# Mamba's scan units across the loop boundary: eight of sixteen in place of four as the head of the third stage, with a new order of steps

## The chip, the cores and the metric

The kernel runs on one core of a Trainium2 chip. The metric is the device time of one execution in microseconds (us); less is better. The core's engines are TensorE (PE, with its weight loads as PEld), VectorE (DVE), ScalarE (ACT), GpSimd (POOL) and SyncE (SP), which here issues all the DMAs. They run side by side, each through its own list of instructions in order, and wait for each other by semaphores.

## The reference, cut to what matters

For each of 32 sequences of 256 tokens by 256 features the reference computes a decoder of two layers in float32, each sublayer followed by a layer norm:

```python
x = _layernorm(x + _L0_attn_ref(x, ...))           # causal attention, 16 heads
x = _layernorm(x + _L0_xattn_ref(x, ctx, ctx, ...)) # mLSTM against the context
x = _layernorm(x + _L0_ffn_ref(x, ...))            # 16 gated columns, the best one is kept
x = _layernorm(x + _L1_attn_ref(x, ...))           # mamba: selective scan over the tokens
x = _layernorm(x + _L1_xattn_ref(ctx, ctx, x, mask, ...)) # cross attention, 16 heads
x = _layernorm(x + _L1_ffn_ref(x, ...))            # attention among the 128 best tokens
```

The part that the change moves is mamba's scan, over 512 inner channels with 16 states each:

```python
dA = jnp.exp(dt_t[..., None] * A[None])
dBx = dt_t[..., None] * B_t[:, None, :] * x_t[..., None]
h = dA * h + dBx
y_t = jnp.sum(h * C_t[:, None, :], axis=-1)
```

The sequences do not depend on each other.

## The kernel before, in words

**Stages and bodies.** The work on one sequence is cut into three stages: FIRST (the steps `attn0_*`, `mlstm_*`, `ffn0_*`, the first layer), SECOND (mamba's projections, convolution and the first scan units) and THIRD (the last scan units, mamba's output, `xattn_*` and `moe_*`). One body does FIRST for sequence b, SECOND for b-1 and THIRD for b-2. There are 34 bodies: FIRST alone, FIRST and SECOND, then a loop of 30 bodies with all three, then SECOND and THIRD, then THIRD alone. Between two bodies is a turn (`turn`, line 1689 on): all engines drain and report, SP waits for the loads and the store that are still under way, clears the semaphores (L399) and lets the engines go.

**Scan units.** The scan is cut into 16 units: four channel groups (ct) of 128 channels by four state groups (ng), u = 4 ct + ng. A unit is one tile of 128 partitions by 4 x 256 values and has five steps: `mamba_m{u}` (DVE, L1338) multiplies dt x by B into the buffer `hs`; `mamba_u{u}` is the exponential of dt A on ACT (L1022, four instructions) and the scan on DVE (L1345); `mamba_c{u}` (DVE, L1351) multiplies by C; `mamba_s{u}` (PE, L652) adds up the states into the PSUM tile `ybank`. After four units `mamba_y{ct}` (DVE, L1360, L1363) takes `ybank` and gates it. The buffers `hs` and `dA` are two deep by the count k of units in the body, so m of the k-th unit waits for the sum s of unit k-2, and the exponential of the k-th for the scan of unit k-2.

**CUT.** The units below `CUT` are in SECOND, the others in THIRD, so that they are the head of the next body. `nth` gives a unit's count in the body and `rest` the number of units carried over:

```python
def nth(steps, u):
    return u - CUT if u >= CUT else u + rest(steps)
def rest(steps):
    return NU - CUT if "mamba_out" in steps else 0
```

**What SECOND needs from the units that were carried over.** The arena `second` is shared. `mamba_x` on ACT (L847, the copy to `mT`) lies on `dxR` and so waits for all carried m's; `mamba_xi` on ACT (L989 and L847) writes `hs` and `xp` and waits for their exponentials and their sums; `mamba_z` waits for their `y`. Then come `mamba_z`, `mamba_conv`, `mamba_bc`, `mamba_dt` and `mamba_sp`. `mamba_bc` stores B and C to DRAM and loads them back broadcast to all partitions (SP, L1644, L1649), `mamba_sp` does the same with dt and dt x (L1656, L1619: 16 loads of 128 KB, for ct 0 and 1). `mamba_m0` waits for these. At `mamba_y0` and `mamba_y1` SP waits for the scans of that ct and loads dt and dt x of ct 2 and ct 3 into the same two buffers (L1619, eight loads of 128 KB each); the turn waits until they have landed.

**Order.** All engines go through one list of steps written out by hand, `ORDER`, and each does of it what is its own, in that order; `part` picks the steps of the stages that a body has. The PSUM banks for matmul results (`bank`, seven of 512 columns) are given out by `Ring` in the order of the list: a fill waits until the bank's last reader has released it. A step that waits holds back all that is behind it on its engine.

**Other steps that the prediction speaks of.** `attn0_x` transposes the input on PE (L414), ACT copies it out (L847), and `attn0_q`, `attn0_k` (L423), `attn0_v` (L447) project it. `attn0_s{p}` is two heads' scores on PE (L458, L463), their maxima on DVE (L1181, L1182) and exponentials on ACT (L886, L887); `attn0_t{p}` transposes them (L474 to L476); `attn0_o{j}` weights the values (L493). `xattn_s{u}` is the like for the cross attention (L682, L687, L1392, L1051), `xattn_t{u}` (L697) its transposes. `ffn0_in` and `ffn0_c0` to `ffn0_c3` are Gelus of projections on ACT (L959, L964); behind `ffn0_c3` the kernel loads ACT's table for logarithm and exponential by hand (L968). `ffn0_top` (L970 on for ACT, L1264 on for DVE) makes the gates' softmax and the one-hot of the best column, which POOL widens (L1515) and the products `ffn0_m0` to `ffn0_m3` on PE (L616) wait for.

Of the kernel before, what the change touches and what calls it, by code (L numbers as in the profile page):

```python
# [15 lines left out]
B_ROW, C_ROW, DT_ROW = 0, 32, 64  # L16
CAP = T // 2
NBANK = 7
CUT = 12
LOG_EXP = "natural_log_exp_and_others"  # L20
MASKED = -float(2 ** 126)

# [65 lines left out]
def units(a, b):  # L88

    return [s for u in range(a, b + 2) for s in  # L90
            ([f"mamba_s{u - 2}"] if u - 2 >= a else []) + ([f"mamba_m{u}"] if u < b else [])
            + ([f"mamba_c{u - 1}"] if a <= u - 1 < b else []) + ([f"mamba_u{u}"] if u < b else [])
            + ([f"mamba_y{(u - 2) // NP}"] if u - 2 >= a and (u - 2) % NP == NP - 1 else [])]


SECOND = (["mamba_x", "mamba_xi", "mamba_z", "mamba_conv", "mamba_bc", "mamba_dt", "mamba_sp"] + units(0, CUT))
THIRD = (units(CUT, NU) + ["mamba_out", "mamba_ln", "xattn_c", "xattn_x", "xattn_kv", "xattn_q", "xattn_s0"]
         + [s for g in range(8) for s in ([f"xattn_s{g + 1}"] if g < 7 else [])
# [5 lines left out]
WITH = {"aTB": "aTA", "mKB": "mKA", "xTB": "xTA"}  # L104

ORDER = """
    mamba_m12 attn0_x mamba_m13 mamba_u12 mamba_u13 mamba_c12 mamba_c13 mamba_m14 mamba_m15 mamba_u14 mamba_u15
    mamba_x attn0_q mamba_c14 mamba_c15 attn0_k mamba_s12 mamba_s13 attn0_v mamba_xi mamba_y3 attn0_s0 mamba_s14
    mamba_s15 attn0_s1 mamba_z mamba_conv mamba_out mamba_ln xattn_c mamba_bc attn0_t0 mamba_dt attn0_s2 mamba_sp
    xattn_x attn0_t1 mlstm_c xattn_kv attn0_t2 attn0_s3 attn0_s4 xattn_q attn0_o0 attn0_t3 attn0_t4 attn0_s5  # L110
    attn0_s6 xattn_s0 xattn_s1 attn0_s7 mamba_m0 mamba_m1 attn0_t5 mamba_u0 mamba_c0 attn0_t6 attn0_t7 attn0_o1
    mamba_u1 xattn_t0 attn0_o2 attn0_o3 xattn_t1 mamba_s0 xattn_s2 xattn_s3 mamba_m2 mamba_c1 attn0_out mamba_u2
    xattn_t2 xattn_t3 attn0_ln xattn_s4 xattn_s5 mlstm_x mamba_s1 mamba_c2 mamba_m3 mamba_m4 mamba_u3 xattn_o0
    mamba_s2 mamba_c3 mamba_u4 xattn_t4 xattn_t5 xattn_s6 xattn_s7 mamba_c4 mlstm_gates mamba_m5 mamba_y0
    mlstm_scans mamba_u5 mamba_s3 mamba_s4 xattn_t6 xattn_t7 mamba_m6 mamba_c5 mlstm_acol mlstm_ebc mamba_u6
    mlstm_p0 mamba_m7 mlstm_p1 mamba_u7 mamba_s5 mlstm_p2 mlstm_p3 mlstm_o0 mlstm_o1 mamba_c6 xattn_o1 mlstm_mean
    mamba_c7 xattn_out mlstm_var mlstm_hn xattn_ln mlstm_ln moe_gate ffn0_x mamba_s6 mamba_s7 mamba_m8 mamba_m9
    moe_rank mamba_u8 mamba_u9 ffn0_in ffn0_c0 ffn0_c1 ffn0_c2 ffn0_c3 ffn0_gate mamba_c8 moe_pick ffn0_top moe_qkv
    moe_s0 moe_s1 moe_s2 moe_t0 mamba_y1 moe_s3 mamba_s8 mamba_c9 moe_t1 ffn0_m0 ffn0_m1 ffn0_m2 mamba_m10 ffn0_m3
    mamba_s9 moe_t2 moe_t3 mamba_m11 mamba_u10 mamba_c10 mamba_u11 moe_o0 moe_o1 mamba_c11 ffn0_out moe_out moe_y  # L120
    mamba_s10 moe_ln ffn0_ln mamba_y2 ffn0_res mamba_s11
""".split()
assert sorted(ORDER) == sorted(FIRST + SECOND + THIRD)

# [1 line left out]
# [9 lines that stand above are left out]
# [6 lines left out]
def build(nc, a, out):  # L141
# [3 lines left out]
    with ctx:  # L145
# [178 lines left out]
        def sig(name):  # L324
            if name not in signals:
                signals[name] = sem(name)
                assert signals[name].num == last_sem[0] + 1 or not signals, name
                last_sem[0] = signals[name].num
            return signals[name]
# [71 lines left out]
        with nc.Block() as block:  # L401
# [424 lines left out]
            def _(act):  # L826
                A = act.activation

                def run(steps):
# [34 lines left out]
                    for s in steps:  # L864
# [149 lines left out]
                        elif s.startswith("mamba_u"):  # L1014
                            u = int(s[7:])
                            k, ct, ng = nth(steps, u), u // NP, u % NP
                            if ng == 0 and u < CUT:
                                act.wait_ge(sig(f"dt_loaded{ct % 2}"), 64 * (ct // 2 + 1))
# [116 lines left out]
            def _(dve):  # L1135
# [6 lines left out]
                def run(steps):  # L1142
# [31 lines left out]
                    for s in steps:  # L1174
# [154 lines left out]
                        elif s.startswith("mamba_m"):  # L1329
                            u = int(s[7:])  # L1330
                            k, ct, ng = nth(steps, u), u // NP, u % NP
                            if u == 0:
                                dve.wait_ge(sig("bc_loaded"), 128)
                            if ng == 0 and u < CUT:
                                dve.wait_ge(sig(f"dx_loaded{ct % 2}"), 64 * (ct // 2 + 1))
# [444 lines left out]
```

## Time and profile before

| | us |
|---|---|
| median of 3 runs | 6281.26 (6280.73 to 6282.14) |
| the profiled execution | 6280.03 |
| its span, first to last instruction | 6278.3 |
| PE busy in the span | 5297.7 (84%) |
| DVE busy | 4743.7 (76%) |
| ACT busy | 3819.5 (61%) |
| POOL busy | 222.6 (4%) |
| mean granted clock of PE | 0.852 |

Busy time is the union of an engine's instructions. A matmul's end is modelled, so a busy PE is not one at its peak. The granted clock is the share of PE's full clock, 2.4 GHz, that it was given; it knows two levels, 1.0 and 0.5 (1.2 GHz). The DMA engines are busy for 18.4% of the span.

### The profile page before, as it was taken

How to read it: one execution, taken by the hardware profiler on the slowest of the kernel's cores; microseconds unless marked ns; L12 is line 12 of the kernel's file. 1: busy time of each engine (PE TensorE's matmuls, PEld its weight loads, DVE VectorE, ACT ScalarE, POOL GpSimd, SP SyncE). 2: the span in 40 equal slices, each digit the busy share in tenths (PEclk: the TensorE clock that was granted, in tenths of full speed). 3: DMA queues.
4: the chain of work that ended last, by engine and by line, in shares of the span. 5: the costliest groups of instructions: out<-in, count | busy, mean ns of one | idle time of the engine just before them, and what ended most of it. 6: DMA issues, size and time to landing. Idle time of an engine off the chain costs nothing. (4 is left out here: it accounts for less than half of the span.)

```text
span 6278.3 us, 107209 instructions
## 1 busy us (share of the span) xinstructions
PE 5297.7 (84%) x40130; PEld 3699.7 (59%) x40130; DVE 4743.7 (76%) x7338; ACT 3819.5 (61%) x9223; POOL 222.6 (4%) x239
## 2 busy tenths in 40 slices
PE   5788888888888888888888888888888888888865
PEld 3556655666656566556566556566656566556543
DVE  2577787777787777787787787777787777777775
ACT  3466656666556666556666556666566666556653
POOL 0000000000000000000000000000000000000000
PEclk8689888889888889888888888898888888888877
DMA  2211212212212211212211112211112211112210
GB/s 66 58 49 50 55 34 58 60 46 55 54 35 56 61 46 48 56 40 56 61 46 48 50 45 56 60 47 48 48 48 56 61 47 48 48 48 56 60 45 7
DMA packets 150336, 316.72 MB, mean 50 GB/s; under 512 B 31008, under 2 KB 98744, under 8 KB 141648
## 3 DMA queue, kind: packets, MB, share of 16 engines
q1 hardware_dynamic: 149968, 310.84, 18.4%
q8 instruction: 350, 5.73, 0.4%
q14 instruction: 18, 0.15, 0.0%
HBM read 267.69 MB, written 42.99 MB: 49 GB/s over the span
## 5 line engine op out<-in xcount | busy, mean ns | idle before, releaser
L1345 DVE TENSOR_TENSOR_SCAN second<-second 128x1024 f32<-128x1024 f32 x512 | 1159.5, 2280 | 212.0 <-ACT second L1022 207.1
L1022 ACT ACTIVATE second<-second,anew 128x255 f32<-128x255 f32 x2048 | 861.0, 505 | 48.0 <-DVE second L1345 40.4
L1338 DVE TENSOR_TENSOR second<-second 128x1024 f32<-128x1024 f32 x512 | 612.3, 1217 | 98.9 <-PE ybank L652 65.5
L1351 DVE TENSOR_TENSOR second<-second 128x1024 f32<-128x1024 f32 x512 | 616.5, 1215 | 2.3
L1051 ACT ACTIVATE third<-bank,xnm 128x256 f32<-128x256 f32 x1024 | 394.5, 482 | 269.4 <-DVE xnm L1392 265.8
L652 PE MATMUL ybank<-second,sumi 128*32 128x256 f32 x4096 | 404.1, 482 | 157.2 <-DVE second L1360 119.4
L414 PE MATMUL bank<-ident,x 128*128 128x128 f32 x640 | 141.1, 373 | 358.1 <-SPq L399 245.4
L1392 DVE TENSOR_REDUCE xnm<-bank 128x4 f32<-128x1024 f32 x256 | 306.8, 1218 | 71.9 <-PE bank L687 71.9
L414 PEld LDWEIGHTS bank<-ident,x 128*128 128x128 f32 x640 | 100.4, 190 | 398.6 <-issue 256.4
L1181 DVE TENSOR_REDUCE nmx<-bank 128x2 f32<-128x512 f32 x256 | 175.7, 686 | 210.3 <-PE bank L463 207.7
L697 PE MATMUL bank<-ident,third 128*128 128x128 f32 x2048 | 315.4, 315 | 7.8 <-ACT third L1051 7.7
L697 PEld LDWEIGHTS bank<-ident,third 128*128 128x128 f32 x2048 | 274.9, 163 | 65.0 <-issue 50.2
L886 ACT ACTIVATE first<-bank,nmx 128x256 f32<-128x256 f32 x512 | 252.5, 493 | 93.9 <-DVE nmx L1182 93.9
L1060 ACT ACTIVATE third<-bank 128x1024 f32<-128x1024 f32 x256 | 252.8, 1013 | 82.1 <-PE bank L697 80.8
L687 PE MATMUL bank<-third 32*128 32x256 f32 x2048 | 292.2, 403 | 0.0
L652 PEld LDWEIGHTS ybank<-second,sumi 128*32 128x32 f32 x4096 | 111.9, 123 | 294.9 <-issue 211.0
L423 PE MATMUL bank<-xT,first 128*128 128x256 f32 x1024 | 260.3, 418 | 0.0
L687 PEld LDWEIGHTS bank<-third 32*128 32x128 f32 x2048 | 176.0, 185 | 122.8 <-issue 110.1
L423 PE MATMUL bank<-second,win 128*128 128x256 f32 x1024 | 236.7, 384 | 2.0 <-ACT second L847 2.0
L463 PE MATMUL bank<-first 32*128 32x256 f32 (+1 forms) x2048 | 237.4, 349 | 0.0
L432 PE MATMUL bank<-first 128*128 128x256 f32 x1024 | 234.2, 388 | 3.4 <-DVE first L1285 3.4
L423 PEld LDWEIGHTS bank<-xT,first 128*128 128x128 f32 x1024 | 215.0, 213 | 33.9
(289 smaller groups left out, 11627.3 us busy)
## 6 DMA issues: line engine op xcount, KB each, us to landing
second<-dt_rows SPq DMA_DIRECT2D x512, 128.0 KB, 3.0
second<-dx_rows SPq DMA_DIRECT2D x512, 128.0 KB, 3.5
first<-in_wproj SPq DMA_DIRECT2D x32, 1024.0 KB, 4.8
first<-in_wcols SPq DMA_DIRECT2D x32, 1024.0 KB, 5.4
second<-bc_rows SPq DMA_DIRECT2D x256, 128.0 KB, 3.0
dt_rows<-second SPq DMA_DIRECT2D x128, 128.0 KB, 2.4
dx_rows<-second SPq DMA_DIRECT2D x128, 128.0 KB, 2.4
x<-in_x SPq DMA_DIRECT2D x33, 256.0 KB, 2.8
```

The source lines that it names most:

```text
L423: last = mm(bk[:, m * n:(m + 1) * n], w[:, k, (m0 + m) * P:(m0 + m + 1) * P], src[:, k, 0:n], start=(k == 0), stop=(k == kt - 1))
L652: last = mm(ybank[32 * g:32 * g + 32, 0:T], sumi[:, :], hs[k % 2][:, g, :], start=(ng == 0), stop=(ng == NP - 1))
L687: last = mm(bk[:, m * T:(m + 1) * T], xqm[o:o + 32, m, j, qt * P:(qt + 1) * P], xkT[o:o + 32, j, :], start=False, stop=(m == 1), skip_grou ...
L697: last = pe.transpose(bk[:, m * P:(m + 1) * P], xpr[:, u % 2, m * T + k * P:m * T + (k + 1) * P], ident[:, :])
L886: A(d[:, (h + 1) * T:(h + 2) * T], bk[:, 0:T], ACT.Exp, bias=nmx[:, p % 2, h:h + 1])
L1022: last = A(dA[k % 2][:, g, 1:T], dtR[ct % 2][:, g, 1:T], ACT.Exp, scale=anew[:, 4 * ct + g, ng:ng + 1])
L1051: last = A(xpr[:, u % 2, (m0 + m) * T:(m0 + m + 1) * T], bk[:, m * T:(m + 1) * T], ACT.Exp, bias=xnm[:, u % 2, m0 + m:m0 + m + 1])
L1060: A(xpT[:, g % 2, :, :, qt * P:(qt + 1) * P], pair.rearrange("p k (m q) -> p k m q", m=4), ACT.Copy).then_inc(ring.free(f"xTA{u}"), 1)
L1338: TTn(hs[k % 2], dxR[ct % 2], brep[:, ng, :].unsqueeze(1).to_broadcast([P, 4, T]), ALU.mult).then_inc(sig("dBx_ready"), 1)
L1345: dve.tensor_tensor_scan(flat, dA[k % 2].rearrange("p g t -> p (g t)"), flat, 0.0, ALU.mult, ALU.add).then_inc(sig("scanned"), 1)
L1351: TTn(hs[k % 2], hs[k % 2], crep[:, u % NP, :].unsqueeze(1).to_broadcast([P, 4, T]), ALU.mult).then_inc(sig("hc_ready"), 1)
L1392: dve.tensor_reduce(xnm[:, u % 2, :], pair.rearrange("p b (m k) -> p (b m) k", m=2), AX.X, ALU.max, negate=True).then_inc(sig("xattn_max"), 1)
```

## The change

`CUT` goes from 12 to 8: the units 8 to 15, in place of 12 to 15, belong to THIRD and are done at the head of the next body. `nth` and `rest` follow by themselves. `ORDER` is a new list of the same 175 steps. Nothing else in the program changes.

```diff
--- before.py
+++ after.py
@@ -16,7 +16,7 @@
 B_ROW, C_ROW, DT_ROW = 0, 32, 64
 CAP = T // 2
 NBANK = 7
-CUT = 12
+CUT = 8
 LOG_EXP = "natural_log_exp_and_others"
 MASKED = -float(2 ** 126)
 
@@ -104,21 +104,21 @@
 WITH = {"aTB": "aTA", "mKB": "mKA", "xTB": "xTA"}
 
 ORDER = """
-    mamba_m12 attn0_x mamba_m13 mamba_u12 mamba_u13 mamba_c12 mamba_c13 mamba_m14 mamba_m15 mamba_u14 mamba_u15
-    mamba_x attn0_q mamba_c14 mamba_c15 attn0_k mamba_s12 mamba_s13 attn0_v mamba_xi mamba_y3 attn0_s0 mamba_s14
-    mamba_s15 attn0_s1 mamba_z mamba_conv mamba_out mamba_ln xattn_c mamba_bc attn0_t0 mamba_dt attn0_s2 mamba_sp
-    xattn_x attn0_t1 mlstm_c xattn_kv attn0_t2 attn0_s3 attn0_s4 xattn_q attn0_o0 attn0_t3 attn0_t4 attn0_s5
-    attn0_s6 xattn_s0 xattn_s1 attn0_s7 mamba_m0 mamba_m1 attn0_t5 mamba_u0 mamba_c0 attn0_t6 attn0_t7 attn0_o1
-    mamba_u1 xattn_t0 attn0_o2 attn0_o3 xattn_t1 mamba_s0 xattn_s2 xattn_s3 mamba_m2 mamba_c1 attn0_out mamba_u2
-    xattn_t2 xattn_t3 attn0_ln xattn_s4 xattn_s5 mlstm_x mamba_s1 mamba_c2 mamba_m3 mamba_m4 mamba_u3 xattn_o0
-    mamba_s2 mamba_c3 mamba_u4 xattn_t4 xattn_t5 xattn_s6 xattn_s7 mamba_c4 mlstm_gates mamba_m5 mamba_y0
-    mlstm_scans mamba_u5 mamba_s3 mamba_s4 xattn_t6 xattn_t7 mamba_m6 mamba_c5 mlstm_acol mlstm_ebc mamba_u6
-    mlstm_p0 mamba_m7 mlstm_p1 mamba_u7 mamba_s5 mlstm_p2 mlstm_p3 mlstm_o0 mlstm_o1 mamba_c6 xattn_o1 mlstm_mean
-    mamba_c7 xattn_out mlstm_var mlstm_hn xattn_ln mlstm_ln moe_gate ffn0_x mamba_s6 mamba_s7 mamba_m8 mamba_m9
-    moe_rank mamba_u8 mamba_u9 ffn0_in ffn0_c0 ffn0_c1 ffn0_c2 ffn0_c3 ffn0_gate mamba_c8 moe_pick ffn0_top moe_qkv
-    moe_s0 moe_s1 moe_s2 moe_t0 mamba_y1 moe_s3 mamba_s8 mamba_c9 moe_t1 ffn0_m0 ffn0_m1 ffn0_m2 mamba_m10 ffn0_m3
-    mamba_s9 moe_t2 moe_t3 mamba_m11 mamba_u10 mamba_c10 mamba_u11 moe_o0 moe_o1 mamba_c11 ffn0_out moe_out moe_y
-    mamba_s10 moe_ln ffn0_ln mamba_y2 ffn0_res mamba_s11
+    mamba_m8 mamba_m9 mamba_u8 mamba_u9 mamba_c8 mamba_c9 attn0_x attn0_q mamba_m10 mamba_s8 mamba_s9 mamba_m11
+    mamba_u10 mamba_u11 attn0_k attn0_s0 attn0_s1 mamba_c10 attn0_s2 mamba_c11 mamba_m12 mamba_m13 mamba_u12
+    mamba_u13 attn0_t0 mamba_s10 mamba_s11 attn0_v attn0_t1 attn0_s3 attn0_t2 mamba_y2 attn0_s4 attn0_s5 mamba_c12
+    mamba_c13 mamba_m14 mamba_m15 attn0_t3 mamba_u14 mamba_x attn0_o0 mamba_c14 mamba_u15 mamba_s12 mamba_s13
+    attn0_t4 attn0_t5 attn0_o1 mamba_c15 mamba_y3 mamba_xi attn0_s6 attn0_s7 mamba_s14 mamba_s15 mamba_z mlstm_c
+    mamba_conv mamba_out mamba_ln xattn_c attn0_o2 mamba_bc attn0_t6 attn0_t7 xattn_x mamba_dt xattn_q xattn_kv
+    mamba_sp attn0_o3 xattn_s0 xattn_s1 attn0_out xattn_t0 attn0_ln xattn_t1 xattn_s2 xattn_s3 mlstm_x xattn_s4
+    xattn_t2 xattn_s5 xattn_t3 xattn_s6 mamba_m0 mamba_m1 mamba_u0 mamba_u1 xattn_t4 xattn_t5 xattn_o0 xattn_s7
+    mamba_c0 mamba_c1 xattn_t6 mlstm_gates mamba_m2 mamba_s0 xattn_t7 mamba_m3 mamba_s1 mlstm_scans mamba_u2
+    xattn_o1 mamba_u3 mlstm_acol mlstm_p0 xattn_out mlstm_p1 xattn_ln mlstm_ebc moe_gate mlstm_p2 moe_rank mlstm_p3
+    mlstm_o0 moe_pick mlstm_o1 moe_qkv moe_s0 mlstm_mean moe_s1 moe_t0 mamba_c2 mamba_c3 mlstm_var moe_s2 moe_s3
+    mamba_s2 mamba_s3 moe_t1 mamba_y0 mlstm_hn moe_t2 mamba_m4 moe_t3 mlstm_ln moe_o0 moe_o1 mamba_m5 mamba_u4
+    mamba_u5 moe_out ffn0_x moe_y ffn0_in ffn0_c0 ffn0_gate mamba_c4 ffn0_top moe_ln ffn0_c1 ffn0_c2 ffn0_c3
+    mamba_s4 mamba_c5 ffn0_m0 ffn0_m1 ffn0_m2 ffn0_m3 mamba_m6 mamba_m7 mamba_u6 mamba_u7 mamba_c6 mamba_s5 ffn0_out
+    mamba_c7 ffn0_ln mamba_y1 ffn0_res mamba_s6 mamba_s7
 """.split()
 assert sorted(ORDER) == sorted(FIRST + SECOND + THIRD)
```

## Rows read from the trace of the kernel before

**Rows 1.** The page, its first line.

```profile
span 6278.3 us, 107209 instructions
```

**Rows 2.** Stretch, us; busy PE, PEld, DVE, ACT, POOL; PE clock; DMA; GB/s.

```profile
173.80:345.70 171.90, 127.17 (x742) 85.29 (x742) 102.11 (x148) 79.50 (x184) 5.12 (x5) 0.72 0.19 53
530.90:721.90 191.00, 165.88 (x1254) 116.66 (x1254) 148.28 (x229) 119.29 (x288) 6.63 (x6) 0.85 0.19 51
...
6012.60:6165.70 153.10, 94.58 (x660) 62.32 (x660) 110.82 (x137) 75.30 (x175) 1.94 (x3) 0.73 0.18 46
```

**Rows 3.** The same of that loop body, cut at the end of `xattn_s7`.

```profile
530.90:623.60 92.70, 89.28 (x673) 64.02 (x674) 70.33 (x90) 70.29 (x157) 1.95 (x3) 0.94 0.22 55
623.60:721.90 98.30, 76.59 (x582) 52.65 (x580) 77.95 (x140) 48.99 (x131) 4.68 (x3) 0.76 0.16 46
```

**Rows 4.** The same: ten us of it, and the last body's units.

```profile
631.00:641.00 10.00, 8.59 (x36) 5.81 (x38) 7.84 (x11) 5.30 (x12) 0.00 (x0) 0.50 0.25 84
...
6165.70:6186.20 20.50, 4.32 (x32) 0.81 (x32) 18.91 (x14) 6.69 (x16) 0.00 (x0) 0.50 0.04 13
```

**Rows 5.** DVE's groups in that body (busy us, mean ns | idle before).

```profile
L1345 DVE TENSOR_TENSOR_SCAN second<-second 128x1024 f32<-128x1024 f32 x16 | 36.2, 2280 | 6.8 <-ACT second L1022 6.7
...
L1351 DVE TENSOR_TENSOR second<-second 128x1024 f32<-128x1024 f32 x16 | 19.3, 1215 | 0.1
...
L1181 DVE TENSOR_REDUCE nmx<-bank 128x2 f32<-128x512 f32 x8 | 5.5, 689 | 6.4 <-PE bank L463 6.3
```

**Rows 6.** Timeline of its first half (start us, us, engine, line, operation).

```profile
531.66 2.36 DVE L1338 TENSOR_TENSOR second<-second 128x1024 f32<-128x1024 f32 x2 [0.90 <-SPq L399]
...
531.89 1.94 PE L414 MATMUL bank<-ident,x 128*128 128x128 f32 x8 [7.70 <-SPq L399]
...
533.02 0.60 ACT L847 ACTIVATE xT<-bank 128x512 f32<-128x512 f32 x1 [3.17 <-PE bank L414]
533.51 3.28 ACT L1022 ACTIVATE second<-second,anew 128x255 f32<-128x255 f32 x8
...
533.67 5.88 PE L423 MATMUL bank<-xT,wq 128*128 128x256 f32 x16
...
539.39 3.62 PE L423 MATMUL bank<-xT,wk 128*128 128x256 f32 x16
...
542.94 1.07 PE L652 MATMUL ybank<-second,sumi 128*32 128x256 f32 x16
...
550.93 0.49 PE L458 MATMUL bank<-triq,identb 128*128 128x384 bf16 x2
...
551.35 0.92 PE L463 MATMUL bank<-first 32*128 32x256 f32 x8
...
553.45 1.02 ACT L989 ACTIVATE second<-bank,convb,convw 128x256 f32<-128x256 f32 x2 [3.88 <-PE ybank L652]
...
591.59 2.35 DVE L1338 TENSOR_TENSOR second<-second 128x1024 f32<-128x1024 f32 x2
...
622.90 2.28 DVE L1345 TENSOR_TENSOR_SCAN second<-second 128x1024 f32<-128x1024 f32 x1
```

**Rows 7.** PE's groups in its first half, shapes kept apart.

```profile
L474 PE MATMUL bank<-ident,first 128*128 128x128 f32 x16 | 4.9, 307 | 1.1 <-ACT first L887 0.7 <-ACT third L1051 0.3
...
L493 PE MATMUL bank<-first 128*32 128x256 f32 x32 | 2.6, 387 | 0.0
```

**Rows 8.** Timeline of FIRST alone, around `ffn0_top`.

```profile
147.95 1.28 ACT L968 ACT_TABLE_LOAD   x1
149.25 0.23 ACT L971 ACTIVATE sm<-sm 128x32 f32<-128x32 f32 x1
...
153.54 1.89 PE L616 MATMUL bank<-identb,first 128*128 128x128 bf16 x16 [6.13 <-POOL first L1515]
```

**Rows 9.** SP's timeline, and the line of its loads, that body.

```profile
660.18 1.82 SPq L1619 DMA_DIRECT2D second<-dx_rows  x4
...
DMA to landing us min/median/max: 2.4/3.5/6.0
```

## The prediction, made before the changed kernel ran

> **What bounds the kernel now.** I read the page first, then the busy time of the engines cut at the turns between bodies, then one loop body as a timeline. The profiled execution has a span of 6278.3 us [rows 1] in a run of 6280.0 us, 1.2 us under the median of 6281.3; the sum below is made against 6280.0. The thirty loop bodies lie between 345.7 and 6012.6 us [rows 2], so one takes 188.9 us, and 0.2% of the run (12.6 us, about the least that a measurement can tell from no change) is 0.4 us a body. The body in rows 2 that takes 191.0 us is one of the longer ones; PE is busy for 165.9 of it, DVE for 148.3, ACT for 119.3. No engine is full: the order of the steps decides how much of each other's work they cover.
>
> Cut where PE ends the last score step of the cross attention (`xattn_s7`), the body has two halves of different kinds [rows 3]. In the first, 92.7 us, PE idles 3.4 us and DVE 22.4: it is **bound by PE**, at a granted clock of 0.94. In the second, 98.3 us, DVE idles 20.3 and PE 21.7: it is **bound by chains**, with DVE the fullest engine, and PE at 1.2 GHz for part of it, as in [rows 4].
>
> **The opening, now.** A scan unit costs DVE 1.18 (its m, half of the pair's 2.36 in [rows 6]) + 2.28 + 1.22 [rows 5] = 4.68 us. Before, four units stand ahead; their last sum on PE lets ACT copy `xi` 22.5 us after the clear, at 553.45 [rows 6], and the first `m0` starts at 591.59, 38.1 us later [rows 6]: this stretch is projections, convolution, `bc`, `dt`, `sp` and the two trips through DRAM, 24 loads of 128 KB among them.
>
> After, eight units stand ahead. `mamba_x` waits for all eight m's, `mamba_xi` for all eight sums, as their buffers overlay the units'. What DVE must do until the eighth sum: 8 x 4.68 = 37.4; six maxima of `attn0_s`, 0.69 [rows 5] and about 0.4 for the half as wide second one, 1.1 x 6 = 6.6 less overlaps, say 6.3; two weighted outputs, 0.8; the start, 0.8: 45.3 us. PE until there: two transposes of inputs 1.94, `attn0_q` 5.88, and `attn0_k` 3.62 with `attn0_v` and `mamba_xi` at the same price, 10.9 [rows 6]; eight sums at 1.07 for two, 4.3; eight score steps at 0.49 + 0.92 less the overlap, 1.3 each, 10.4 [rows 6]; six transposing steps at 4.9/8 and the two kinds of transposes that end behind it, 0.8 each, 4.8; two `attn0_o` at 2 x 2.6/4 = 1.3, 2.6 [rows 7]. That is 40.8. So the opening turns **from PE's to DVE's**. To it come waits, as `m` of unit k waits for the sum of unit k-2, which PE does only behind other steps. The one I can place: ACT does the exponentials of two units, 3.28 us together, ahead of the copy of x0T, which stood first, at 533.02 [rows 6]. `attn0_q`, 2.8 us after the clear before, so starts at 4.8 and ends at 10.7, and behind it `s8` at 11.2, while DVE is ready for `m10` at 0.8 + 2 x 4.68 less 0.2 of overlap, 10.0. It waits 1.2 us. `m12` behind `attn0_t0`, `m14` behind `attn0_t3` and `attn0_o0`, and `y3` behind two score steps: 1.8 us between them, bounded by 0 and by 4, as many as three such steps of PE last. The eighth sum is at 48.3 us.
>
> **The rest of the first half.** PE's list until the end of `xattn_s7` is the same as before but for one sum more, 0.5. Its idle time: 48.3 - 40.8 = 7.5 in the opening and 2 behind it (before: 1 at the start and 2.4 behind). 89.3 + 0.5 + 7.5 + 2 = 99.3, against 92.7: **6.6 us lost**. `m0` can start 38.1 us behind 48.3, at 86.4; the order comes to it at about 92, so the DRAM trips hide, with 5 us to spare.
>
> **The second half.** By its start DVE has done eight units and m and u of two more, 37.4 + 6.9 = 44.3; before, at 622.90, it had done eight units and one m more and began that one's scan [rows 6], until 623.6 37.4 + 1.2 + 0.7 = 39.3. So 5.0 us less is left: 78.0 - 5.0 = 73.0 [rows 3]. With the same 20.3 us of idle, 93.3. I take the same idle as the chains (`mlstm`, the gate and rank of `moe`, `ffn0`) keep their steps, and about the same mix of units lies between. The sum, 99.3 + 93.3 = 192.6, stands against 191.0: **+1.6 us a body, +48 us for thirty**. The ends: 15.3 us idle, if the 5.0 us that DVE has less to do also shorten the chains that wait for it, and 24, if DVE waits out both table loads below and a microsecond more.
>
> Two terms in this half are put at zero together. `ffn0_top` now stands behind `ffn0_c0`, not behind `ffn0_c3`: its exponentials go between Gelus. In the body of FIRST alone PE waited 6.1 us for the top's one-hot at 153.54 [rows 8]; beside three column steps most of this would be covered (down to -3 in a full body, where other work covers it already). Against it ACT must load its table for the exponential and again for Gelu, where one load of 1.28 us stood [rows 8]: two more, 2.6 us; four, 5.1, if the logarithm and the exponential of `moe_ln` behind it change tables too. By what is waited for this is 0 to +4.
> The row has the first exponential 0.02 us behind the load's end [rows 8]. The Trainium skill, ScalarE: Activation LUTs, "What ACT_TABLE_LOAD costs", puts a switch at about 2.66 us, load and drain together; the trace agrees on the load and shows no drain. By the page two loads would be 5.3 us, and the body up to 2.7 longer.
>
> **The edges.** The last body has THIRD alone: its first four units with their sums took 20.5 us, 18.9 of it DVE busy [rows 4], and four more are bare: +18.7. The second body (FIRST and SECOND, 171.9 us, DVE 102.1 [rows 2]) loses four units: between 5, as its chains stay, and 18.7; I take 12, the middle. The table and top trade is worth -3 in each of the first two bodies (-6.1, plus two loads), where little else covers it. The last but one (153.1 us) has four units more ahead of `mamba_xi` and four fewer behind: 0, between -10 and +10. Together +1. On SP's queue the loads of `mamba_y0` move behind the two weight loads, and are needed in the next body only; the x0 load moves behind the store of the output, some 20 us before the end: both 0, up to +1 if the output comes late. POOL's clearing of `xp` waits for the eighth unit's exponentials, before the eighth sum for which the copies of `xi` wait, and its copy of x3 is read at the body's end: 0.
>
> 6280.0 + 48 + 1 + 1.2 = 6330 us, **0.8% slower**. Its own range is 6290 to 6390.
>
> **Rivals.** *The second half closes up (faster).* `moe` ends well ahead of `ffn0` now, two units instead of four stand in the tail, and the top lies beside the columns. If the idle time of DVE there falls from 20.3 to 15.4, the body is 187.7, 3.3 under 191.0: 6282 - 99 = 6183 us. It decides as soon as 1.6 us of the 20.3 go. For it: DVE, the fullest engine there, has 5 us less to do, and chains that wait for it come through sooner. Against: the three chains keep their length, and ACT has more to do. Chance 0.35.
> *Both cancel*, the body within 0.4 us of today's: 6281. Chance 0.09. This is also the case that the change does not do what it says, as its idle time only moves.
> *The clock falls in the opening.* Where units ran almost alone the granted clock was 0.50 [rows 4], the lower level of 1.2 GHz, PE busy 4.3 of 20.5 us; in the first half as it is, PE is 96% busy at 0.94 [rows 3]. The new opening has PE busy 41 of 48 us, in pieces. The sums and projections take 1.6 times as long at the lower level: `attn0_q`, half in it, took 5.88 against 3.62 for the equal `attn0_k` [rows 6]. If half of the 41 us are at it, PE needs 20 x 0.6 = 12 us more; 7.5 are idle anyway, and some 5 us a body are left: +150 on the forecast, 6480 us. Chance 0.13.
> The Trainium skill, TensorE: Matmul & The Clock Gate, Part 1, has the lower clock as the default that activity releases; by that rule this rival gains.
> *The turn waits for the loads.* `mamba_y1` now issues the last eight loads behind the body's last scan, and the turn waits for them. Four issues take 1.82 us and a load up to 6.0 us to land [rows 9]: up to 9.7 us. Behind the scan DVE has still two c steps, 1.22 each [rows 5], the sum and the two norms that end `ffn0`, and `y1`: an estimate of 10 us. So it hides by little; at worst +2 us a body, 6390. Chance 0.05.
>
> **Numbers.** The forecast has 0.38. Slower: 0.38 + 0.13 + 0.05 = 0.56; same 0.09; faster 0.35. The range goes from 6150 (most of the first rival) to 6480 (most of the clock rival); outside lie 0.09 below it and 0.08 above.
>
> **What would show it.** Right: a body of 192 to 193 us; the eighth sum at 48, `xattn_s7` ending at 99, DVE over 90% busy in the first 45 us and PE about 85%; DVE idle near 20 us behind it; at least two more table loads a body. Wrong: a second half under 90 us (first rival); a clock under 0.8 in the opening (third); an SP wait for loads at the turn (fourth); a start of `m0` that waits for a landing would put the error into the 38.1 us.

## The result: faster by 1.1%, where a loss was forecast

The changed kernel takes 6210.1 us (median, 6190.2 to 6235.8), the kernel before 6281.7 in the same session: a ratio of 0.989, with a 95% interval of 0.987 to 0.991. The forecast was 6330. The profiled execution took 6190.2 us, the quickest of those timed; it is read below with that in mind.

The page of the changed kernel: its span, part 1, the clock of part 2, and two groups of part 5.

```profile
span 6188.4 us, 107237 instructions
...
PE 5103.1 (82%) x40130; PEld 3560.3 (58%) x40130; DVE 4734.8 (77%) x7338; ACT 3976.0 (64%) x9347; POOL 248.2 (4%) x239
...
PEclk8799899989888999999999999999998989988977
...
L1345 DVE TENSOR_TENSOR_SCAN second<-second 128x1024 f32<-128x1024 f32 x512 | 1182.4, 2340 | 31.8 <-ACT second L1022 31.3
...
L1338 DVE TENSOR_TENSOR second<-second 128x1024 f32<-128x1024 f32 x512 | 632.0, 1269 | 89.3 <-PE ybank L652 60.5
```

The windows of its fourth body, whole and cut at the end of `xattn_s7`; the columns are those of [rows 2].

```profile
501.10:686.50 185.40, 158.98 (x1254) 111.68 (x1254) 147.59 (x229) 124.06 (x292) 7.31 (x6) 0.91 0.19 52
501.10:596.10 95.00, 87.73 (x681) 61.59 (x682) 74.94 (x94) 72.17 (x163) 1.95 (x3) 0.96 0.20 51
596.10:686.50 90.40, 71.25 (x574) 50.09 (x574) 72.65 (x136) 51.89 (x130) 5.37 (x3) 0.85 0.19 53
```

Set these beside [rows 2, 3]. PE does the same matmuls in both second halves (574 against 582, the missing ones being the sums of one unit), but is busy for 71.3 us in place of 76.6, mostly because its granted clock is 0.85 there in place of 0.76. DVE has 5.3 us less to do, where 5.0 were forecast, and is idle for 17.8 us in place of 20.3. In this body the first half lost 2.3 us, less than forecast, and the second gained 7.9.

One body is not enough here. In one execution the bodies differ by 3 us before and by 7 after, with the place at which the clock falls. The body that I predicted from is one of the long ones before, and the only full one whose first half takes 92.7 us; in the others it takes about 89.8. The following means are over 28 full bodies (the fourth to the thirty-first), each from clear to clear, worked out from the traces. "Low" is the time in the half at the lower level, 1.2 GHz, first and second half; the last column is DVE's idle time in the second.

| kernel | body | first half | second half | low | DVE idle |
|---|---|---|---|---|---|
| before | 189.1 | 89.9 | 99.2 | 4.2 + 48.5 | 21.2 |
| after | 186.0 | 97.0 | 89.0 | 10.9 + 22.6 | 16.2 |

Thirty times -3.1 is -93 us; the four bodies at the edges, 576.2 us before, take 579.1: +2.9. The sum is the 90 us between the two profiled executions; by the medians it is 72, as the profiled one was the quickest.

### The profile page after: what moved, and what is told of

Same layout as the page of the kernel before. It is cut to its first block, busy times and chain, and to the rows that moved or that the text cites. A ratio compares the mean times of both kernels' runs of the same rounds, so it can differ in the third digit from the quotient of the medians.

```text
span 6188.4 us, 107237 instructions
## 1 busy us (share of the span) xinstructions
PE 5103.1 (82%) x40130; PEld 3560.3 (58%) x40130; DVE 4734.8 (77%) x7338; ACT 3976.0 (64%) x9347; POOL 248.2 (4%) x239
## 4 chain that ended last, share of the span: by engine, by line
PE 51%; DVE 18%; DMA 10%; issue 9%; ACT 9%; SPq 1%; DVEq 0%; POOL 0%; ACTq 0%; another core or an unknown queue 0%
DMA x<-in_x 10%; PE bank L423 10%; PE bank L432 6%; PE bank L687 4%; DVE second L1345 3%; PE bank L697 3%; DVE second L1338 3%; PE bank L493 2%; PE bank L682 2%; DVE second L1351 2%; PE bank L563 2%; PE bank L538 2%; PE bank L713 2%; PE bank L511 2%; PE ybank L652 2%
## 5 line engine op out<-in xcount | busy, mean ns | idle before, releaser
L1345 DVE TENSOR_TENSOR_SCAN second<-second 128x1024 f32<-128x1024 f32 x512 | 1182.4, 2340 | 31.8 <-ACT second L1022 31.3
L1338 DVE TENSOR_TENSOR second<-second 128x1024 f32<-128x1024 f32 x512 | 632.0, 1269 | 89.3 <-PE ybank L652 60.5
L1351 DVE TENSOR_TENSOR second<-second 128x1024 f32<-128x1024 f32 x512 | 611.6, 1216 | 0.2
L652 PE MATMUL ybank<-second,sumi 128*32 128x256 f32 x4096 | 336.7, 406 | 239.8 <-DVE second L1351 239.4
L652 PEld LDWEIGHTS ybank<-second,sumi 128*32 128x32 f32 x4096 | 97.1, 110 | 380.8 <-DVE second L1351 332.6
L414 PE MATMUL bank<-ident,x 128*128 128x128 f32 x640 | 115.1, 310 | 207.9 <-issue 107.2
L925 ACT ACTIVATE first<-bank,acol 128x256 f32<-128x256 f32 x256 | 121.3, 474 | 254.8 <-PE bank L538 253.8
L697 PE MATMUL bank<-ident,third 128*128 128x128 f32 x2048 | 274.1, 280 | 9.3 <-ACT third L1051 7.5
L836 ACT ACTIVATE lnF<-agF,epsc 128x2 f32<-128x2 f32 x128 | 37.6, 293 | 360.1 <-DVE agF L1154 360.1
L697 PEld LDWEIGHTS bank<-ident,third 128*128 128x128 f32 x2048 | 225.0, 142 | 76.2 <-issue 51.0
L432 PEld LDWEIGHTS bank<-first 128*128 128x128 f32 x1024 | 205.4, 203 | 97.9 <-DVE first L1285 67.3
```

The source lines that it names most:

```text
L432: last = mm(bk[:, t * D:(t + 1) * D], src[:, k, t * P:(t + 1) * P], w[:, k, :], start=(k == 0), stop=(k == kt - 1))
L652: last = mm(ybank[32 * g:32 * g + 32, 0:T], sumi[:, :], hs[k % 2][:, g, :], start=(ng == 0), stop=(ng == NP - 1))
L697: last = pe.transpose(bk[:, m * P:(m + 1) * P], xpr[:, u % 2, m * T + k * P:m * T + (k + 1) * P], ident[:, :])
L1338: TTn(hs[k % 2], dxR[ct % 2], brep[:, ng, :].unsqueeze(1).to_broadcast([P, 4, T]), ALU.mult).then_inc(sig("dBx_ready"), 1)
L1345: dve.tensor_tensor_scan(flat, dA[k % 2].rearrange("p g t -> p (g t)"), flat, 0.0, ALU.mult, ALU.add).then_inc(sig("scanned"), 1)
L1351: TTn(hs[k % 2], hs[k % 2], crep[:, u % NP, :].unsqueeze(1).to_broadcast([P, 4, T]), ALU.mult).then_inc(sig("hc_ready"), 1)
```

## What was tried

My theory after this result: the second half gained because the new order breaks up PE's waits there, so the clock stays high for longer. The rivals: the old half simply had too much for DVE, or the new order serves DVE whatever the clock does.

Here is the wait in the kernel before. Windows of its fourth body, behind `xattn_s7`, and PE's timeline across the edge of them:

```profile
623.60:630.20 6.60, 3.96 (x24) 1.54 (x22) 6.60 (x7) 3.82 (x10) 0.00 (x0) 1.00 0.53 117
630.20:657.50 27.30, 25.09 (x174) 15.66 (x178) 19.07 (x23) 14.67 (x37) 0.00 (x0) 0.50 0.12 40
```

```profile
626.77 0.78 PE L652 MATMUL ybank<-second,sumi 128*32 128x256 f32 x5
631.01 1.08 PE L652 MATMUL ybank<-second,sumi 128*32 128x256 f32 x8 [3.45 <-DVE second L1360]
```

The sum of unit 4 (`mamba_s4`) waits 3.45 us until DVE, behind a c step, its gate work and an m step, has read the last sums (L1360, `mamba_y0`). Inside this wait, at 630.2, the clock falls to 0.50. It stays there for 27.3 us, 25.1 of which PE is busy. So one wait of 3.4 us sits ahead of 27 us of matmuls at the lower level. This was in the trace when I predicted, in part even in [rows 4], and I did not ask what began it.

**The waits filled, both kernels.** TensorE does idle bf16 matmuls of 256 columns at places where it waited, six in the kernel before and nine in the changed one. Nobody reads their results: they go into the bank that the next fill overwrites. Not every wait is filled: some of 1 to 2.5 us stay, and so does the one across the turn. The places and counts in the kernel before: `mamba_s4` 14, `mlstm_ebc` 6, `mlstm_hn` 10, `ffn0_x` 14, `moe_qkv` 4, `moe_t0` 6; in the changed one as here:

```diff
+WARM = {"attn0_q": (6, "q0"), "mamba_s11": (5, "v0"), "xattn_out": (5, "y4"), "mlstm_ebc": (10, "ebc"),
+        "mlstm_hn": (6, "hnT"), "moe_out": (5, "fo"), "moe_y": (5, "y5"), "ffn0_gate": (10, "gate"),
+        "ffn0_out": (6, "y2")}
...
+                    def warm(n, name):
+                        bk = ring.open(pe, name)
+                        for _ in range(n):
+                            mm(bk[:, 0:T], identb[:, :], triq[:, 0:2, :].rearrange("p c k -> p (c k)"),
+                               start=True, stop=True, skip_group_check=True)
                     for s in steps:
+                        if s in WARM and "moe_y" in steps and "ffn0_x" in steps:
+                            warm(*WARM[s])
```

> The kernel before, with idle matmuls put on PE where it waited in the second half of a loop body (54 of 256 bf16 columns in six places, the widest 3.4 us, ahead of mamba_s4). Clock theory (the second half of the changed kernel got shorter as PE stayed at its upper level there): the low-clock time of the second half falls from 48 us to under 25, the body from 189.1 to about 184, the run to 6130 to 6170 us. Order theory (the chains were regrouped, the clock only follows): the idle matmuls fill idle time, the clock may rise, but the time stays within 10 us of 6281.

> The changed kernel with idle matmuls in nine of PE's waits. Clock theory: low-clock time falls from 33 us a body, bodies of 187.7 us vanish in favour of those of 183, the run is at 6110 to 6150 us. Order theory: no change from the changed kernel, 6190 to 6236 us. If the idle matmuls stand in the way of late steps: 5 to 20 us slower, with PE's waits shorter and those of DVE longer.

Measured: 6046.4 us for the kernel before (ratio 0.963, 0.961 to 0.965) and 6042.5 for the changed one (0.962, 0.961 to 0.964). Both lie under the bands of the clock theory, by 84 and 68 us. The second half of the fourth body, first of the filled kernel before, then of the filled changed one:

```profile
614.80:704.00 89.20, 72.14 (x638) 51.15 (x636) 77.39 (x140) 48.60 (x131) 4.68 (x3) 0.90 0.18 51
```

```profile
594.00:678.40 84.40, 68.57 (x623) 48.84 (x621) 72.69 (x136) 51.87 (x130) 5.37 (x3) 0.94 0.20 57
```

PE does 56 matmuls more in the first of them than before and is busy for less time, at 0.90 in place of 0.76. The mean body is 180.9 us in both kernels. With the waits filled nothing is left of the 72 us between them: the 4 us are inside what can be told. The matmuls add work to PE and take none away, so the 235 us that the kernel before gains can only come through the clock. The two filled kernels are not at the same clock, though: the low time of a body is 25.6 us in the filled kernel before (7.0 + 18.6) and 20.5 in the filled changed one (10.3 + 10.2).

**One wait alone.** The kernel before, with the filler only ahead of `mamba_s4`:

```diff
+WARM = {"mamba_s4": (14, "xTA6")}
```

> Edit: the kernel before with 14 idle bf16 matmuls of 256 columns between attn-free steps at one place alone, ahead of mamba_s4 (their bank is overwritten by the fill that follows; every result is unchanged). In the trace of before a low-clock stretch of 27.3 us starts in TensorE's 3.4 us wait at that place. Clock theory (the change gained because the clock stays high in the second half): the stretch at 96 us goes, low-clock time of a body falls by 15 to 27 us, and by the slope seen between bodies (0.33 us of length per us of low clock) the body falls by 4 to 6 us and the run ends at 6110 to 6170 us. Rival (TensorE's waits matter for themselves, not for the clock): the idle work changes nothing, 6275 to 6290.

And the kernel before with no filler, but this step two places later in the order:

```diff
-    mlstm_scans mamba_u5 mamba_s3 mamba_s4 xattn_t6 xattn_t7 mamba_m6 ...
+    mlstm_scans mamba_u5 mamba_s3 xattn_t6 xattn_t7 mamba_s4 mamba_m6 ...
```

> Edit: the kernel before with the single step mamba_s4 moved behind xattn_t7 in the order, no idle work. Clock theory: the 3.4 us wait of TensorE ahead of mamba_s4 is broken up, the low stretch that begins there goes or starts elsewhere and later; low-clock time of a body under 45 us and the run at 6130 to 6260. Rival (order without clock): VectorE's u4/c5 chain is what counts, mamba_s4 later by two transposes delays the sum of unit 4 and the run is 6280 to 6310.

Measured: 6190.8 us (0.986, 0.985 to 0.988) and 6183.2 us (0.985, 0.984 to 0.987). Moving **one step past two transposes** brings more than the whole change did. PE's timeline of the moved version:

```profile
623.25 1.09 PE L697 MATMUL bank<-ident,third 128*128 128x128 f32 x8 [0.39 <-ACT third L1051]
624.71 1.09 PE L697 MATMUL bank<-ident,third 128*128 128x128 f32 x8 [0.36 <-ACT third L1051]
626.31 0.64 PE L652 MATMUL ybank<-second,sumi 128*32 128x256 f32 x8 [0.51 <-DVE second L1360]
```

The wait of 3.45 us is now three of under 0.6. The clock falls later, at 99.5 us of the body (in `mlstm_ebc`'s wait), and for 20.5 us. The low time of a body goes from 52.7 to 44.1 us, the body from 189.1 to 185.9. In the version with the filler it goes to 42.9, less than I had expected, since a new stretch of 17.1 us begins at 103; hence 6191 and not the 6110 to 6170 that I wrote. Each edit does away with the single wait of 3.45 us, but takes only 9 to 10 us of low time off a body, not the 27 behind it. From the kernel before to these two and to the filled one the body shortens by 0.30 to 0.37 us for each microsecond of low clock.

The change does not fit on this line. Its body has 19.2 us less of low clock (52.7 to 33.5), which would be 6 to 7 us of length, and gained 3.1; filled, it has 5.1 less and gained nothing. So I estimate, from these slopes, that the change as such costs 1.5 to 4 us a body, and that the clock pays for it and more.

**One half of the change at a time.** Eight units ahead of the turn with the changed order up to `xattn_s7`, and behind it the old order, its unit steps renumbered and those already done left out; and twelve units with the old order first and the new one behind:

```diff
-CUT = 12
+CUT = 8
...
-    xattn_s7 mamba_c4 mlstm_gates mamba_m5 mamba_y0 mlstm_scans mamba_u5 mamba_s3 mamba_s4 ...
+    xattn_s7 mamba_c0 mlstm_gates mlstm_scans mamba_s0 ...
```

The second leaves CUT at 12 and takes the change's order behind `xattn_s7`, each unit's number raised by four, after the four steps that are still open there (`mamba_m5`, `mamba_y0`, `mamba_u5`, `mamba_s3`).

> CUT 8 and the changed order up to xattn_s7; behind it the steps in the order of before (units by their count in the body). If it is the new order of the second half that took the idle time, this half goes back to 93 to 95 us (forecast of the prediction: 93.3), body 190 to 192, run 6310 to 6370 us. If it is the lesser work of DVE there (5.3 us), whatever the order: half 89, run 6190 to 6230 us. Clock theory: the half follows its low-clock time, 0.33 us for each us of it.

> CUT 12 and the order of before up to xattn_s7; behind it the order of the changed kernel (units by their count in the body). If the new order of the second half took the idle time: DVE idle 16 in place of 21, half 94, body 184, run about 6130 us, faster than both. If the gain hangs on the cut: half 99 or more, 6281 or slower. Clock theory: as for the other hybrid, by its low-clock time.

Measured: 6442.6 us (1.026, 1.024 to 1.027) and 6231.5 us (0.993, 0.991 to 0.994), 73 us above my band and 100 above what I had written. By bodies:

| | old order behind | new order behind |
|---|---|---|
| twelve units first | 189.1 | 187.2 |
| eight units first | 194.1 | 186.0 |

The eight units alone cost 5.0 us a body; 3.1 of them are a wait at the turn that only this combination has (shown below). The new order alone gains 1.9 in the old kernel and 8.1 in the new, the same 3.1 among them. In the old kernel it gains 1.9 although the low time of a body falls by 16.0 us (52.7 to 36.7), so it costs something of its own there too. The second half with eight units and the old order, fourth body:

```profile
618.50:714.20 95.70, 71.89 (x574) 49.34 (x572) 72.82 (x136) 46.87 (x126) 4.68 (x3) 0.81 0.18 50
```

DVE has 72.8 us of work there, as in the change, and idles for 22.9 (23.4 on the mean). Without the 3.1 us at the turn that is 20.3 on the mean: my forecast of 93.3 us with 20.3 of idle describes this kernel, and not the one that was made.

**Is it all clock?** The kernel with eight units first and the old order behind, with its waits filled (`mamba_s11` 5, `mlstm_acol` 5, `mlstm_ebc` 8, `mlstm_hn` 10, `ffn0_x` 14, `moe_qkv` 4, `moe_t0` 6):

> Edit: after_first_old_second (eight units ahead of the turn, but before's order behind xattn_s7; 6442.6 us) with TensorE's waits filled by idle matmuls. Clock theory: the 400 us between the filled change (6042.5) and this order were lost clock, and filling gives nearly all back: 6040 to 6120, low-clock time in the second half under 22 us from 38.4. Rival (the old order of the second half is worse for VectorE by itself): the low-clock time falls, but the run stays above 6250.

Measured: 6280.0 us (1.001, 0.9995 to 1.001). The rival won this one: the low time of the second half fell from 38.4 to 23.7 us and 163 us came back, but 238 did not. SyncE's timeline at the end of the fourth body (clear at 703.2), and DVE's last and first instruction around it:

```profile
695.62 0.41 SPq L1679 DMA_DIRECT2D out<-yB  x1
696.08 1.86 SPq L1629 DMA_DIRECT2D second<-dt_rows  x4
697.98 1.81 SPq L1629 DMA_DIRECT2D second<-dx_rows  x4
```

```profile
699.11 0.73 DVE L1172 TENSOR_SCALAR x<-first,agF,rsF 128x256 f32<-128x256 f32 x2
703.87 1.22 DVE L1348 TENSOR_TENSOR second<-second 128x1024 f32<-128x1024 f32 x1 [4.03 <-SPq L400]
```

The eight loads of `mamba_y1` stand behind the store of `moe_ln` on SyncE's queue, which waits for x6. The turn then waits for their landing, with DVE done: from DVE's last instruction to the clear it is 3.3 us on the mean, with and without the filler, and 0.1 in the kernel before and in the changed one. This is the fourth rival of the prediction, seen in another kernel. Its test moves `mamba_y1` ahead:

```diff
-    ... ffn0_out moe_out moe_y mamba_s6 moe_ln ffn0_ln mamba_y1 ffn0_res mamba_s7
+    ... ffn0_out moe_out moe_y mamba_y1 mamba_s6 moe_ln ffn0_ln ffn0_res mamba_s7
```

> Edit: hybrid_filled (6280.0 us) with mamba_y1 moved from behind ffn0_ln to behind moe_y, so that SyncE's eight loads of mamba_y1 are issued ahead of its wait for moe_ln. In hybrid_filled they are issued 7.5 us before the clear and the queue waits 3.5 us for the last of them, with VectorE at its end. Theory (the turn waits for the loads): VectorE's end to the clear is 0.5 us as in the other kernels, the body 185.5 and the run 6165 to 6185. Rival (something else is late behind them): over 6230.

Measured: 6149.7 us (0.979, 0.977 to 0.980), 130 us less, and 15 under my band. The body takes 4.6 us less (188.9 to 184.3). DVE's wait at the turn is back at 0.1 us, which is 3.1 of them; the low time fell too, from 33.4 to 27.3 us, which at 0.3 would be 1.8. The loads are issued at 686.4, 11 us ahead of the clear:

```profile
686.38 1.70 SPq L1629 DMA_DIRECT2D second<-dt_rows  x4
688.12 1.81 SPq L1629 DMA_DIRECT2D second<-dx_rows  x4
```

What remains to `after_filled` is 107 us, 3.4 a body. This kernel has 27.3 us of low clock a body against 20.5; at 0.3 that is 2.0. The other 1.4 I leave open.

**The other corners, filled.** `before_s4_moved` with the other waits filled, and `old_first_after_second` filled (`xattn_t6` 14 and the places of the changed kernel behind it):

> Edit: before_s4_moved (the kernel before with mamba_s4 behind xattn_t7, 6183 us) with TensorE's other waits filled. Theory (the clock explains the difference of the cuts, and beside it both are bound by the same VectorE work): as both filled kernels, 6020 to 6050. Rival (the one step moved frees VectorE too): 5960 to 6010.

> Edit: old_first_after_second (twelve units, the order of before up to xattn_s7 and the new one behind it, 6231.5 us) with TensorE's waits filled. Theory that the new order of the second half is worth something only where eight units leave VectorE less to do there: 6040 to 6080, as before_filled (6046.4). Rival (the new order is better for either cut by itself): 5960 to 6030.

Measured: 6063.3 us (0.965, 0.963 to 0.967), 13 us over the band, and 6050.7 us (0.963, 0.961 to 0.964), inside its band. The first has 28.2 us of low clock a body against 25.6 in the filled kernel before, which fits its body of 181.9 us against 180.9; where the difference begins stays open. The filled kernel before, the filled changed one and `ofas_filled` are within some 8 us of each other.

**GpSimd beside VectorE.** Group L1345 has risen from 2280 to 2340 ns on the page, and L1338 from 1217 to 1269. DVE's and GpSimd's timelines of the changed kernel around `mamba_m5` and `mamba_u4`:

```profile
646.58 1.19 DVE L1338 TENSOR_TENSOR second<-second 128x1024 f32<-128x1024 f32 x1
...
648.74 2.12 DVE L1338 TENSOR_TENSOR second<-second 128x1024 f32<-128x1024 f32 x1
650.78 3.35 DVE L1345 TENSOR_TENSOR_SCAN second<-second 128x1024 f32<-128x1024 f32 x1
```

```profile
648.50 1.27 POOL L1507 TENSOR_TENSOR x<-x,pbr 128x512 f32<-128x512 f32 x1 [87.60 <-DVE x L1162]
649.73 2.25 POOL L1511 TENSOR_TENSOR first<-x,lnbr 128x512 f32<-128x512 f32 x1
```

While GpSimd adds, the same multiply takes 2.12 us and not 1.19, and the scan 3.35 and not 2.28. To test it, hold the adds until the scans are done:

```diff
                             pool.wait_ge(sig("x2_ready"), 2)
+                            if "mamba_u5" in steps:
+                                pool.wait_ge(sig("scanned"), nth(steps, 5) + 1)
                             pool.tensor_tensor(x1[:, :, :], x2[:, :, :],
```

> Edit: after_filled with GpSimd's adds of ffn0_top held until VectorE's scan of mamba_u5 is done. In the trace of the changed kernel VectorE's multiply of mamba_m5 takes 2.12 us and the scan of u4 3.35 us while GpSimd adds, against 1.22 and 2.28 elsewhere. Theory (GpSimd's adds slow VectorE's instructions beside them): both return to 1.2 and 2.3 us; the body gains up to 2 us (run 5980 to 6030) unless the same slowing moves to the instructions that now stand beside the adds, or ffn0_top's lateness takes it back (6035 to 6060). Rival (they are slow for their own operands): m5 and u4 stay at 2.1 and 3.4 us.

> Edit: the changed kernel as it is, with GpSimd's adds of ffn0_top held until VectorE's scan of mamba_u5 is done, and no idle work. With the waits filled the same wait gave 71.7 us (6042.5 to 5970.8). Theory that the gain is VectorE's own time (2.0 us a body, 30 bodies and two at the edges): 6130 to 6160 from 6210. Rival (the waits that it moves change where the clock falls): off that range to either side, between 6080 and 6230, with low-clock time of the second half away from 22.6 us by more than 3.

Measured: 5970.8 us on the filled kernel (0.951, 0.950 to 0.953), 71.7 less and 9 under the band, and 6153.3 on the changed kernel itself (0.981, 0.979 to 0.982), 56.8 less by the medians and inside the band; its four times (6148 to 6156) all lie under the changed kernel's (6190 to 6236). The same instructions, without GpSimd beside them:

```profile
642.22 1.21 DVE L1338 TENSOR_TENSOR second<-second 128x1024 f32<-128x1024 f32 x1
643.42 4.47 DVE L1345 TENSOR_TENSOR_SCAN second<-second 128x1024 f32<-128x1024 f32 x2
```

So the operands are not the cause: the same ones at the same place take 1.21 and 2.24 us. The second add shows it too: 2.25 us in the changed kernel, 1.27 when held back. In the scan units this costs 2.0 us a body. Not all of it is new: in the kernel before the adds stand beside `moe`'s instructions of L1408, one of which takes 1.36 us there (at 672.52 in its fourth body) and 0.43 in the changed kernel.

The Trainium skill, SBUF — State Buffer, "Who interferes with whom", states that a VectorE instruction with two SBUF inputs contends with a GpSimd instruction that reads SBUF; the traces agree: the multiply took 2.12 us beside the adds and 1.21 without them.

**The table loads.** ScalarE's timeline in the changed kernel from `ffn0_c0` to `ffn0_c1`:

```profile
658.53 0.83 ACT L964 ACTIVATE first<-bank,bcols 128x256 f32<-128x256 f32 x2
659.38 1.28 ACT L971 ACT_TABLE_LOAD   x1
660.67 0.23 ACT L971 ACTIVATE sm<-sm 128x32 f32<-128x32 f32 x1
662.27 0.23 ACT L973 ACTIVATE sm<-sm 128x32 f32<-128x32 f32 x1 [1.36 <-DVE sm L1269]
662.51 1.28 ACT L836 ACT_TABLE_LOAD   x1
663.81 0.29 ACT L836 ACTIVATE lnB<-agB,epsc 128x2 f32<-128x2 f32 x1
664.12 1.28 ACT L837 ACT_TABLE_LOAD   x1
665.42 0.20 ACT L837 ACTIVATE rsB<-lnB 128x2 f32<-128x2 f32 x1
665.64 1.28 ACT L964 ACT_TABLE_LOAD   x1
```

Four loads stand where none stood, the case of "four" in the prediction. Part 1 of the page has 9347 - 9223 = 124 instructions more on ACT: four in each of the thirty loop bodies and two in each of the first two. Two of them are `moe_ln`'s. I moved it twice: behind `ffn0_c3` in `after_filled`, then behind `ffn0_m3` in `filled_poolwait`.

```diff
-    ... ffn0_top moe_ln ffn0_c1 ffn0_c2 ffn0_c3 mamba_s4 mamba_c5 ffn0_m0 ...
+    ... ffn0_top ffn0_c1 ffn0_c2 ffn0_c3 moe_ln mamba_s4 mamba_c5 ffn0_m0 ...
```

> Edit: the changed kernel with its waits filled (after_filled, 6042.5 us), and moe_ln moved behind ffn0_c3, so that exp, ln and gelu tables of ScalarE change two times less in a body. The four added table loads of a body are 4 x 1.28 = 5.1 us of ScalarE between ffn0_c0 and ffn0_c1, where VectorE waits for ffn0_m0. Theory that the loads are on the path: a body loses 1.3 to 2.6 us, the run is 5960 to 6005. Rival (the path there goes through other work): 6035 to 6050.

```diff
-    ... ffn0_top moe_ln ffn0_c1 ffn0_c2 ffn0_c3 mamba_s4 mamba_c5 ffn0_m0 ffn0_m1 ffn0_m2 ffn0_m3 ...
+    ... ffn0_top ffn0_c1 ffn0_c2 ffn0_c3 mamba_s4 mamba_c5 ffn0_m0 ffn0_m1 ffn0_m2 ffn0_m3 moe_ln ...
```

> Edit: filled_poolwait (5970.8 us) with moe_ln moved behind ffn0_m3. In filled_ln_later moe_ln stood ahead of VectorE's four ffn0_m multiplies, and they waited for its table load: m0 at 165.6 us instead of 163.2. Behind them it should delay nobody: theory (the two loads between ffn0_top and ffn0_c1 are on VectorE's path, and only their place in its queue spoiled the gain): ffn0_m0 at 160.0 to 160.5 from 161.6, body less by 1.0 to 1.6 us, run 5920 to 5945. Rival (the path goes through ffn0_out and TensorE): 5965 to 5985.

Measured: 6139.5 us (0.978, 0.976 to 0.980), 97 us **worse** than `after_filled` and outside both bands; and 5938.5 us (0.946, 0.945 to 0.948), 32 better than `filled_poolwait`. The first edit saved its loads, but `moe_ln` stands ahead of c5 and of the four `ffn0_m` products on DVE's queue as well, and DVE now waits there until ACT, behind the column steps, has its logarithm and exponential: the first product went from 163.2 to 165.6 us of the body, PE then waited 3.8 us ahead of the next sum, and the clock fell there (low time in the second half 19.5 us, from 10.2). The second edit has the saving without the queue: the first product at 159.3 us on the mean, from 161.0. This is **the best version found, 5.4% under the kernel before**. Its second half:

```profile
594.00:675.60 81.60, 68.42 (x621) 48.90 (x621) 72.02 (x136) 49.08 (x128) 4.39 (x3) 0.93 0.20 59
```

In it `mamba_c5` takes 2.70 us and not 1.21, and it has moved beside GpSimd's copy of the one-hot; that the copy is the cause is read from the two timelines and was not tested. GpSimd first, then DVE:

```profile
654.45 1.89 POOL L1529 COPY first<-ohb 128x2048 bf16<-128x2048 bf16 x1 [4.17 <-DVE ohb L1287]
```

```profile
654.72 2.70 DVE L1363 TENSOR_TENSOR second<-second 128x1024 f32<-128x1024 f32 x1
```

**Are eight units needed?** The same two edits on `ofas_filled`, twelve units (the wait is for the scan of `mamba_u9`):

> Edit: ofas_filled with the two edits that brought after_filled from 6042.5 to 5938.5 us: GpSimd's adds of ffn0_top held until VectorE's scan of mamba_u9, and moe_ln behind ffn0_m3. If these are independent of the cut, it is 104 us (95 to 115) under ofas_filled. If eight units are needed for the best kernel, it stays above 5960; if not, it comes to 5900 to 5950.

Measured: 6006.2 us (0.956, 0.954 to 0.958), only 44 us under `ofas_filled` where I had 95 to 115. So the best version has eight units, by 68 us. The second half gained 2.9 us a body (91.2 to 88.3), as much as with eight units (2.7, 84.4 to 81.7). But the first half lost 1.3 (90.2 to 91.5), with 8.1 us of low clock in it from 4.9, where that of eight units gained 0.7. So the difference lies in the first half, which the edits do not touch. The clock is a likely part of it, at 0.3 to 0.4 about 1 of the 1.3 us; what moves it there was not tried.

## The prediction, step by step

- **The first half: right in its sum, in part by luck.** Forecast 6.6 us lost, measured 7.1 (89.9 to 97.0). PE's idle time grew by 4.4 us there (3.5 to 7.9), where 6.1 were forecast, and its busy time by 2.7 (86.4 to 89.1), where 0.5 were: the low time rose from 4.2 to 10.9 us, and that made up for the shorter waits. The eighth sum ends at 48.0 us on the mean (48.3 forecast), `attn0_q` at 11.1 (10.7), `m10` starts at 11.7 (11.2), `m0` at 90.7 (not before 86.4, about 92). The DRAM trips hide.
- **DVE's work in the second half: right.** 5.0 us less forecast, 5.3 measured (78.0 to 72.7 on the mean).
- **"With the same 20.3 us of idle": the step that failed.** DVE's idle time fell from 21.2 to 16.2 us, and the second half ended at 89.0, not 93.3. I had kept the idle time because the chains keep their steps. That holds for the old order: with it and eight units DVE idled 23.4 us a body, 3.1 of them at the turn, and 20.3 are left. But the change also wrote a new order behind `xattn_s7`, in which no sum waits 3.4 us and `moe` runs between the heads of `mlstm`. Low clock in the half fell from 48.5 to 22.6 us, and PE's busy time from 77.5 to 68.9. I priced PE's matmuls in the opening at either level, and those of the second half at none, though [rows 3] has 0.76 there. How much of the 5.0 us of idle time went by the clock and how much by the new order's own sequence was not separated.
- **The first rival had the place and the size, for another reason.** It gave 6183 us with 15.4 of idle. It named DVE's smaller load, and `moe` and the top moving in the order, but not the clock. The smaller load alone did not do it: the old order with the same load did not close up.
- **The table loads and the top, 0 together: mis-sized.** There are four loads. Moving two of them off the path brought 32 us, about 1 us a body; the other two were not tried alone.
- **GpSimd: put at 0.** I looked at its clearing and at when its copy is read, not at what its adds do to DVE beside them: 57 us, measured by holding them back, of which the kernel before had paid a part in L1408.
- **The clock in the opening: did not decide, but was not nothing.** In the first ten microseconds it was low for part of the time, and hardly behind them. The 6.7 us more of low time in the first half are some 2 to 2.5 us a body at the slope above (an estimate), where this rival had 5. The windows of the changed kernel's first 45 and first 10 us:

```profile
501.10:546.10 45.00, 38.41 (x296) 25.98 (x300) 42.95 (x40) 30.69 (x74) 0.11 (x1) 0.92 0.04 13
501.10:511.10 10.00, 6.63 (x32) 5.00 (x36) 8.99 (x6) 4.78 (x11) 0.00 (x0) 0.64 0.17 56
```

- **The turn waiting for the loads: not here.** The clear comes 0.1 us behind DVE's last instruction. It is a real mechanism, at 3.1 us a body with eight units and the old order.
- **The edges: +2.9 us, +1 forecast, by luck.** The last body +21.6 (18.7 forecast), the second -18.8 (-12 and -3), the first -9.6 (-3), the last but one +9.7 (0).

## What to carry to other kernels

When PE's groups run slower in one stage than in another, look for where the clock falls and at the wait ahead of it. Here a wait of 3.4 us stood ahead of 27 us at the lower level; moving one step, or matmuls that nobody reads, took 9 to 10 us of low time away and 1.4 to 1.5% off the run, and filling six waits 27 us and 3.7%. When a change comes with a new order, price the order by its own waits; the idle time of one order is not carried over to another. And give each moved step its place in every queue: `moe_ln` lost 97 us and won 32 with the same two loads saved, by its place in DVE's.

## What the runs showed of the hardware

- The granted clock fell to 0.50 inside a wait of PE of 3.45 us and stayed there for 27.3 us, with PE busy for 25.1 of them.
- DVE instructions beside a GpSimd add were longer, 2.12 us for 1.21 and 3.35 for 2.28, and went back when the adds were held; the second add itself took 2.25 us beside them and 1.27 without. Beside a GpSimd copy one took 2.70 us for 1.21, which was not tested.
- A table load took 1.28 us, and the logarithm and the exponential of `moe_ln` between Gelus brought one ahead of each.
- The same program's bodies differ by 3 to 7 us in one execution, as the place at which the clock falls moves from body to body (in the changed kernel 183 us with 26 us of low clock, 188 with 41). Its runs spread over 46 us and those of the best version, whose bodies differ by 0.5, over 4; that the one comes from the other is likely, not shown.
